# Spacing the two halves of a query group's rounding two row tiles apart in a fused attention and expert kernel

**Profile.** The page is one execution under the profiler, slowest core; times in us unless marked ns, Lnnn a source line. Parts: engine busy times, 40 slices in busy tenths (PEclk is TensorE's granted clock), DMA queues, the critical chain, the costliest instruction groups (busy, mean ns, idle before and its releaser), DMA issues.

```text
span 3349.7 us, 74978 instructions
## 1 busy us (share of the span) xinstructions
PE 2795.0 (83%) x20560; PEld 2675.4 (80%) x20561; DVE 2068.4 (62%) x6460; ACT 1747.3 (52%) x4674; POOL 1661.8 (50%) x1810
## 2 busy tenths in 40 slices
PE   0124999999999999999999999998069999999998
PEld 0114888888888888888888888887069999999998
DVE  6874777777777777777777777777432222222222
ACT  0124766666666666667666666765133333333332
POOL 0475445655555555555555555553124444444444
PEclk9999999999999999999999999999579999999999
DMA  3220000000000000000000000000532222222222
GB/s 105 71 66 19 12 13 13 16 13 13 16 13 11 18 13 11 19 13 11 16 16 11 13 16 13 13 14 12 162 72 36 36 36 36 37 36 36 36 36 32
DMA packets 130269, 98.73 MB, mean 29 GB/s; under 512 B 54189, under 2 KB 119370, under 8 KB 130106
## 3 DMA queue, kind: packets, MB, share of 16 engines
q0 software_dynamic: 42032, 41.71, 7.5%
q1 hardware_dynamic: 88202, 56.62, 6.4%
HBM read 58.94 MB, written 39.05 MB: 29 GB/s over the span
## 4 chain that ended last, share of the span: by engine, by line
PE 42%; DVE 18%; ACT 16%; issue 13%; POOL 4%; SPq 3%; DMA 2%; DVEq 2%; ACTq 1%; POOLq 0%
PE bank L1100 15%; PE bank L1115 8%; PE bank L990 5%; PE bank L967 4%; ACT qh L777 4%; ACT p_hi L790 4%; DVE oT L1297 3%; ACT prob L783 3%; PE bank L1108 3%; DVE nmax L1273 3%; ACT prob L763 3%; DVE qh L1244 3%; SPq L392 2%; POOL xs L535 2%; PE bank L1000 2%
## 5 line engine op out<-in xcount | busy, mean ns | idle before, releaser
L990 PE MATMUL bank<-p_hi,vs 88*128 88x262 f32 x3456 | 683.3, 306 | 122.0 <-DVE oT L1297 118.3
L967 PE MATMUL bank<-kT,qh 128*128 (+1 forms) x4000 | 655.4, 295 | 32.6 <-ACT prob L783 26.8
L990 PEld LDWEIGHTS bank<-p_hi,vs 88*128 88x128 f32 x3456 | 495.5, 191 | 194.6 <-DVE p_lo L1284 96.0
L1284 DVE TENSOR_TENSOR p_lo<-bank,p_hi 88x384 fp32r<-88x384 f32 (+1 forms) x800 | 431.3, 539 | 252.6 <-ACT p_hi L790 246.7
L967 PEld LDWEIGHTS bank<-kT,qh 128*128 128x128 f32 x4000 | 553.3, 192 | 39.9 <-issue 39.2
L783 ACT ACTIVATE prob<-bank,nmax 128x262 f32<-128x262 f32 (+1 forms) x800 | 381.2, 477 | 357.7 <-DVE nmax L1273 353.2
L790 ACT ACTIVATE p_hi<-bank 88x384 fp32r<-88x384 f32 (+1 forms) x800 | 384.3, 480 | 291.3 <-PE bank L976 290.4
L1497 DVE TENSOR_TENSOR stage<-stage,bank 128x384 f32<-128x384 f32 x276 | 153.0, 554 | 476.3 <-ACT stage L879 361.3
L879 ACT ACTIVATE stage<-bank 128x384 f32<-128x384 f32 x276 | 135.8, 492 | 566.9 <-PE bank L1100 566.9
L1273 DVE TENSOR_REDUCE nmax<-bank 128x1 f32<-128x262 f32 (+1 forms) x800 | 339.0, 424 | 139.3 <-PE bank L967 111.9
L621 POOL DMA_INDIRECT who<-who_out,slot_u x192 | 224.0, 1167 | 390.5 <-DVE idc L1386 332.4
(11 more groups left out here) (191 smaller groups left out, 4923.1 us busy)
## 6 DMA issues: line engine op xcount, KB each, us to landing
xe<-x SPq DMA_DIRECT2D x32, 281.2 KB
wd<-WdT SPq DMA_DIRECT2D x1, 4608.0 KB, 16.9
x_in<-xs SPq DMA_DIRECT2D x32, 133.4 KB
x_res<-xs SPq DMA_DIRECT2D x32, 132.0 KB
out<-hres SPq DMA_DIRECT2D x32, 132.0 KB
n_rows<-n SPq DMA_DIRECT2D x32, 132.0 KB
who<-who_out,slot_u POOLq DMA_INDIRECT x192, 3.3
stage<-WgT SPq DMA_DIRECT2D x8, 384.0 KB, 3.6
```

The source lines that it names most:

```text
L967: ins = pe.matmul(bank[r % 2][0:n, 0:KEEP], qh[:, q, 128 * r:128 * r + n], kT[:, bass.ds((b & 1) * 4 * KEEP + k * KEEP, KEEP)], start=(i = ...
L990: ins = pe.matmul(bank[4 + j][:, 0:KEEP], vs[:, t, part], p[:, t, at], start=(n == 0 and t == 0), stop=(n == len(products) - 1 and t == 2))
L1284: dve.tensor_tensor(p_lo[:, :, at], bank[2 + r % 2][0:TILE, 0:384].rearrange("p (t q) -> p t q", t=3)[:, :, 0:n], p_hi[:, :, at].bitcast(F ...
```

**Starting point.**

| what | value |
|---|---|
| median of three runs | 3349.38 us |
| profiled execution | 3351.48 us, span 3349.7 us |
| PE busy | 2795.0 us, 83% |
| DVE busy | 2068.4 us, 62% |
| ACT busy | 1747.3 us, 52% |
| POOL busy | 1661.8 us, 50% |
| attention stretch, 1000 to 1400 us | PE 368.01, DVE 308.33, ACT 272.70, POOL 219.22 us of 400; granted clock 0.98 |

**Reference program.**

```python
h = tok(x)                                  # 32 x 375 x 192 -> the 262 best rows of each batch, 32 x 262 x 192
q, k, v = split(layernorm(h) @ w_qkv + b)   # 12 heads of 16
attn = einsum('bhnm,hg->bgnm', q @ k.T, w_l) + b_l
attn = softmax(attn)
attn = einsum('bhnm,hg->bgnm', attn, w_w) + b_w
h = h + (attn @ v) @ w_proj + b_proj
h = h + ffn(layernorm(h))                   # router, top 2 of 8 experts, silu(x Wg) * (x Wu) @ Wd
```

**Patch.** q_hi and q_lo take the half j as an argument. Half 0 stays where the group was; half 1 is done two row tiles later, on ScalarE and on VectorE. No instruction is added or taken away, and the semaphore counts stay.

```diff
-            def q_hi(b, g):
+            def q_hi(b, g, j):
 
                 k = b * NG + g
-                for j in range(2):
-                    act.wait_ge(q_full_ready, 2 * k + j + 1)
-                    nc.scalar.activation(qh[:, 2 * j, g * GW:(g + 1) * GW], q_full[:, g % 2, j, :], ACT.Copy).then_inc(qh_hi, 1)
+                act.wait_ge(q_full_ready, 2 * k + j + 1)
+                nc.scalar.activation(qh[:, 2 * j, g * GW:(g + 1) * GW], q_full[:, g % 2, j, :], ACT.Copy).then_inc(qh_hi, 1)
...
-                        if group_slot(g) == r and g < NG - 1 and nxt:
-                            act.wait_ge(s_psum, b * RT + last_tile(GH * g + GH - 1) + 1)
-                            q_hi(b + 1, g)
-                        if group_slot(g) == r and g == NG - 1 and this and prev:
-                            act.wait_ge(s_psum, b * RT)
-                            q_hi(b, g)
+                        for j in range(2):
+                            if group_slot(g) + 2 * j == r and g < NG - 1 and nxt:
+                                act.wait_ge(s_psum, b * RT + last_tile(GH * g + GH - 1) + 1)
+                                q_hi(b + 1, g, j)
+                            if group_slot(g) + 2 * j == r and g == NG - 1 and this and prev:
+                                act.wait_ge(s_psum, b * RT)
+                                q_hi(b, g, j)
...
-            def q_lo(b, g):
+            def q_lo(b, g, j):
 
                 k = b * NG + g
-                at = slice(g * GW, (g + 1) * GW)
-                dve.wait_ge(qh_hi, 2 * k + 1)
-                dve.tensor_tensor(qh[:, 1, at], q_full[:, g % 2, 0, :], qh[:, 0, at].bitcast(F32), ALU.subtract).then_inc(qh_lo, 1)
-                dve.wait_ge(qh_hi, 2 * k + 2)
-                dve.tensor_tensor(qh[0:CB, 3, at], q_full[0:CB, g % 2, 1, :], qh[0:CB, 2, at].bitcast(F32), ALU.subtract).then_inc(qh_lo, 1)
+                rows, at = (slice(0, CA), slice(0, CB))[j], slice(g * GW, (g + 1) * GW)
+                dve.wait_ge(qh_hi, 2 * k + j + 1)
+                dve.tensor_tensor(qh[rows, 2 * j + 1, at], q_full[rows, g % 2, j, :], qh[rows, 2 * j, at].bitcast(F32),
+                                  ALU.subtract).then_inc(qh_lo, 1)
...
-                        if group_slot(g) + 1 == r and g < NG - 1 and nxt:
-                            q_lo(b + 1, g)
-                        if group_slot(g) + 1 == r and g == NG - 1 and this and prev:
-                            q_lo(b, g)
+                        for j in range(2):
+                            if group_slot(g) + 2 * j + 1 == r and g < NG - 1 and nxt:
+                                q_lo(b + 1, g, j)
+                            if group_slot(g) + 2 * j + 1 == r and g == NG - 1 and this and prev:
+                                q_lo(b, g, j)
```

More of the change, by code:

```diff
@@ L854, in _ @@
             for g in range(NG):
-                q_hi(0, g)
+                for j in range(2):
+                    q_hi(0, g, j)
             batches(act, body)
@@ L1444, in _ @@
             for g in range(NG):
-                q_lo(0, g)
+                for j in range(2):
+                    q_lo(0, g, j)
             batches(dve, body)
```

**Estimate beforehand.** TensorE, about 92% busy in attention, was taken to bound the kernel, idling on VectorE's accumulation; 2.2 us a batch over 31 steady batches gave 68 us, less about 10 for new waits: 3291 us, range 3255 to 3335.

**Effect.** Slower: a run takes 0.63% more time than it did.

The changed kernel takes 3372.66 us (median of 4 runs, 3371.17 to 3375.11) against 3350.45 us before (4 runs): a ratio of 1.0063, 95% interval 1.005 to 1.0077. It is slower by 22 us where 59 us less was forecast.

A forecast was written before the change was run, and what follows sets the result against it.

The forecast's parts named there:

- small new waits: Allowance of about 10 us on the whole time, taken off the forecast gain of 68 us.
- batch of 64.3 us: Time a batch takes in the attention stage, TensorE busy about 92%, with 3.8 us waiting for VectorE's accumulation into oT.
- Group 0: First spaced query group: TensorE's wait of 0.60 us a batch behind its two back-to-back VectorE subtractions was to go.
- Group 1: Second spaced query group: the wait of 0.64 us a batch behind its VectorE subtractions was to go.
- the echo: About 0.3 us a batch of further waiting, forecast to go with the waits of 0.60 and 0.64 us.
- Group 2: Third spaced query group: about 0.5 of its 1.52 us wait was to go; its second half joins the slot arithmetic.
- Group 3: Last spaced query group: 0.2 us a batch to go; second rounding lands among ScalarE's busiest tiles, at the key projection's eviction.
- GpSimd off the path: GpSimd gets query buffers back two tiles later, but its own long waits each batch should keep that off the path.
- The way to the other side: Rival: kT and 1.52 us waits each grow about a microsecond, 1.2 given back; near 3375 us; chance of slower 0.05.
- half a burst fits the slack: On VectorE, a half of about 0.96 us should fit a row tile's slack, where two cost about 0.6 us of stall.

**Why the prediction was wrong.**

The prediction was that spacing the halves would free TensorE of 2.2 us of waits a batch, 68 us in all and about 59 after small new waits. The kernel became 22 us slower (3350.45 to 3372.66 us).

**The main cause is that the waits came back.** A batch is worked in 25 row tiles, and the halves of four query groups (0 to 3) were spaced. In batches in which TensorE kept the full clock (in the changed kernel all but the last 0.4 us, which lie in a wait), the kernel before takes 62.45 us and the changed kernel 62.87: 0.42 us more, 13 us in 31 batches, where 2.2 us less was forecast. Nearly the whole miss is in tiles 13 to 21, behind groups 0 and 1: 1.5 us less was forecast for them and 1.03 us more came (21.71 to 22.74 us), which is 80 us in 31 batches.

**The second cause is TensorE's clock.** The trace from 300 to 2270 us has 64.8 us at 1.2 GHz before and 150.2 us after. Against the batch at full clock this costs 1.25 us a batch before (63.70 against 62.45) and 1.59 us after (64.46 against 62.87), so it adds 0.34 us a batch, 11 us in all. That and the 13 us are 24 us, of 22 measured. The clock's whole share in the changed kernel is larger, since the kernel before paid for it too. A run shows most of this share: the whole change, and eight products into an unused bank in the wait ahead of the scores of tile 0, took 3333.48 us, 39 less. The stretch from the scores of tile 24 to those of tile 0 kept its 4.23 us, the time at the lower clock fell from 150.2 to 27.3 us, and the two tiles behind the wait fell from 5.60 to 4.38 us. The prediction did not look at the clock, though its profile had a mean of 0.98 in the stretch. Its batch of 64.3 us is one in which the clock fell, right behind the group 0 wait that it counted. That fall, in 19 of 29 batches before, is gone with the wait. In its place the clock falls behind the wait ahead of tile 0 and behind the router's products at tiles 18 and 19.

Of the terms of the sum, group by group. "At full clock" means here the kernel before against the change with the eight products, in batches that have none of the lower clock. A time "to" or "at" a tile runs from the start of the scores of the tile before it to the start of its own:

- *Group 0, forecast -0.6 us a batch.* Right only where it was looked for: the time to tile 13 fell from 4.00 to 3.32 us. It came back a few tiles later. With groups 0, 2 and 3 spaced and group 1 back to back, tiles 17 to 21 take 12.70 us instead of 11.57, because the waits ahead of tiles 17 and 18 are 1.28 and 0.29 us instead of 0.48 and none. So group 0 cost about 0.45 us a batch.
- *Group 1, forecast -0.9 (0.6 and the echo).* Wrong in sign. Its second half now stands at tile 17 with the router's arithmetic on VectorE, and waits of 0.53 and 0.87 us stand ahead of tiles 20 and 21, where the kernel before had none. Tiles 17 to 21 take 13.28 us instead of the 12.70 with group 1 back to back: another 0.58 us.
- *Group 2, forecast -0.5.* Right in size: -0.27 and -1.04 us at tiles 23 and 24, +0.88 at tile 0, -0.43 in sum. The collision with the slot arithmetic, which the prediction named, does happen; it turned the 1.5 us wait for the accumulation into a 1.5 us wait for the exponential, since tiles 24 and 0 share a bank. The clock falls behind this new wait.
- *Group 3, forecast -0.2.* Right: -1.40 us at tiles 4 and 5, +1.22 at tiles 7 and 8, where the second rounding delays p_lo and kT, -0.18 in sum.
- *GpSimd off the path.* Right for the change. It waits 178.9 us in 1640 us for its query buffers now, and TensorE's waits on it are 0.5 us. With the eight products they are 8.2 us, up to 2.8 us at once.

The way to the other side that was named (kT and slot arithmetic each a microsecond worse) gave nearly the measured time, 3375 us, by luck: kT's wait grew by 0.4 us, group 2 gained, and groups 0 and 1 did not give back the 1.2 us that it counted on.

The failed step is the premise that half a burst fits the slack, so that the waits behind groups 0 and 1 go: they moved to tiles 17 to 21 and grew, +1.03 us a batch instead of -1.5. The second is that a microsecond of wait was counted as a microsecond of time, with the clock left out: +0.34 us a batch. Why VectorE's work behind tile 13 takes back more than was spared was not isolated. From tile 10 to tile 21 it is busy 82% of the time before and 81% with the change, and no run spaced group 0 alone.

The Trainium skill, "TensorE: Matmul & The Clock Gate", section "What's actually happening", says that "the default state is throttled, and activity releases the throttle". The trace agrees: activity alone, without use, kept the clock up (27.3 us at the lower clock instead of 150.2). The same page's "Terms" puts the penalty at the throttled time times one half; for tiles 1 and 2 with 2.97 us at the lower clock that would be an estimate of 1.48 us a batch, and the measured difference is 1.22 us.

**What stays open.** Why the same wait of 1.50 us ahead of tile 0 is followed by a fall of the clock in 22 of 31 batches of the changed kernel and in 9 of 31 where only group 2 is spaced (3326.01 us, the fastest). The wait is identical; what differs is the pattern of the other waits and the length of the batch. With group 1 alone back to back there were 201.4 us at the lower clock and 3385.6 us, with the same eight products 54.6 us and 3327.5 us. The runs show that the arrangement decides, and not by what rule.

**What to carry to other kernels.**

When TensorE is the busiest engine and its granted clock is below 1 anywhere in the steady state, a change in the order of other engines' work moves the clock as well as the waits. Tell the two apart by comparing only turns of the loop that ran at full clock: here such a batch was 0.42 us longer, which neither the mean batch nor the sum of the waits shows. Where a wait on TensorE can't be removed, a few useless products in it are a cheap test, and here they made the changed kernel 39 us faster, and 16 us faster than the kernel before. And before a burst is spread over later tiles, look at what else stands there: a spared wait may only move, and come back larger.

**What the hardware showed that was not expected.**

- Eight extra products of 128 x 128 with 128 x 262 in each batch, 1.12 us of work, cost nothing (62.87 us a batch at full clock with and without them) and gained 39 us (3372.66 to 3333.48 us), or 58 us where the clock fell more often (3385.6 to 3327.5 us).
- The clock was at 1.2 GHz behind waits of TensorE of only 1.3 to 1.5 us, in some batches and not in others. Three products with p_hi take 1.00 us there and 0.60 otherwise.
- It also fell behind shorter waits: in the kernel before behind a wait of 0.60 us and the one-column products that follow it, in the changed kernel behind a wait of 0.53 us and the router's products. What part these products have in it was not isolated.
- What a fall costs differs by its place. In the kernel before a batch with a fall at tiles 14 and 15 takes 64.35 us instead of 62.45, 1.90 more, and the waits ahead of tiles 17 and 18 behind it grow; in the changed kernel a batch with a fall at tiles 18 and 19 alone takes 63.29 instead of 62.87, 0.42 more, and the waits ahead of tiles 20 and 21 shrink.
- More waiting can be faster: 5.60 us of waits a batch with 23.9 us at the lower clock took 3344.84 us, 5.16 us with 150.2 us took 3372.66 us.
